# Gate choices multiplied by ranks on GpSimd, and gate parts, turns and fillers assigned to single beats of the first layer

**Trace summary.** One profiled execution on the slowest core, in us unless ns is written; L12 is line 12 of the kernel. 1 busy time (PEld: TensorE's weight loads), 2 busy tenths in 40 slices (PEclk: granted clock), 3 DMA queues, 4 the chain that ended last, 5 costly groups with the idle time before them and its releaser, 6 DMA issues.

```text
span 271.9 us, 4527 instructions; the slowest of 8 cores (269.6 to 271.9 us)
## 1 busy us (share of the span) xinstructions
PE 257.8 (95%) x1509; PEld 205.8 (76%) x1509; DVE 217.9 (80%) x622; ACT 157.3 (58%) x389; POOL 164.7 (61%) x118
## 2 busy tenths in 40 slices
PE   8979799897999999999999999999999999999983
PEld 7767576565676667788888888888888888888972
DVE  4988799799685536767987987987988888889476
ACT  2388597967769765735634644653653663655502
POOL 3497400513502750798597597687878959639982
PEclk9999799999999999999999999999999999999998
DMA  4700000020000201210201202112022003100000
GB/s 126 228 25 2 0 0 4 0 80 0 0 2 0 80 1 62 96 59 18 81 16 61 78 4 77 44 36 77 3 75 80 0 0 108 51 0 0 0 2 19
DMA packets 3480, 10.84 MB, mean 40 GB/s; under 512 B 385, under 2 KB 898, under 8 KB 3330
## 3 DMA queue, kind: packets, MB, share of 16 engines
q1 hardware_dynamic: 3312, 10.49, 12.1%
q10 hardware_dynamic: 146, 0.07, 0.1%
HBM read 10.43 MB, written 0.13 MB: 39 GB/s over the span
## 4 chain that ended last, share of the span: by engine, by line
PE 68%; DVE 15%; POOL 8%; issue 4%; ACT 3%; DMA 1%; POOLq 0%; DVEq 0%; ACTq 0%
PE psum L864 14%; PE psum L866 13%; PE psum L865 13%; PE psum L992 8%; PE psum L1079 5%; DVE max_pad L1267 5%; PE psum L1062 4%; PE psum L883 4%; PE psum L932 2%; POOL p_sum L438 2%; POOL wo_lo L395 2%; POOL part L421 1%; DMA x_all<-in_x 1%; PE psum L849 1%; POOL p_sum L441 1%
## 5 line engine op out<-in xcount | busy, mean ns | idle before, releaser
L622 ACT ACTIVATE prod<-psum,gates 128x128 f32<-128x128 f32 x192 | 54.8, 371 | 50.0 <-PE psum L866 50.0
L1292 DVE SCALAR_TENSOR_TENSOR v_f<-psum,gates,v_f 128x128 f32<-128x128 f32 x256 | 69.6, 342 | 6.0 <-PE psum L866 6.0
L864 PE MATMUL psum<-wv_hi,x_hi 128*128 128x512 f32 x128 | 56.3, 439 | 0.1
L866 PE MATMUL psum<-wv_lo,x_hi 128*128 128x512 f32 x128 | 50.5, 394 | 0.0
L865 PE MATMUL psum<-wv_hi,x_lo 128*128 128x512 f32 x128 | 50.3, 393 | 0.0
L1267 DVE TENSOR_REDUCE max_pad<-psum 128x1 f32<-128x1024 f32 x32 | 38.4, 1217 | 6.8 <-PE psum L883 6.4
L669 ACT ACTIVATE prob<-psum 128x512 f32<-128x512 f32 x64 | 34.7, 603 | 11.7 <-PE psum L1079 11.4
L1290 DVE TENSOR_SCALAR v_f<-psum,gates 128x128 f32<-128x128 f32 x64 | 19.5, 346 | 23.2 <-PE psum L866 22.6
L421 POOL TENSOR_TENSOR part<-prod 128x768 f32<-128x768 f32 x16 | 29.5, 1843 | 10.4 <-ACT prod L622 10.4
L390 POOL TENSOR_TENSOR wv_lo<-raw_v,wv_hi 128x1024 fp32r<-128x1024 f32 x8 | 19.2, 2403 | 23.9 <-ACT wv_hi L585 14.8
L438 POOL TENSOR_TENSOR p_sum<-prob 128x1024 f32<-128x1024 f32 x8 | 19.1, 2382 | 21.3 <-ACT prob L689 15.9
(11 more groups left out here) (167 smaller groups left out, 482.8 us busy)
## 6 DMA issues: line engine op xcount, KB each, us to landing
raw_v<-in_wv SPq DMA_DIRECT2D x8, 512.0 KB, 3.8
raw_o<-in_wo SPq DMA_DIRECT2D x7, 512.0 KB, 3.8
wqk_s<-in_wqk SPq DMA_DIRECT2D x1, 1024.0 KB, 6.5
x_all<-in_x SPq DMA_DIRECT2D x2, 256.0 KB, 3.5
raw_v<-in_wo SPq DMA_DIRECT2D x1, 512.0 KB, 5.7
w_in_s<-in_w_in SPq DMA_DIRECT2D x1, 256.0 KB, 5.0
out<-acc SPq DMA_DIRECT2D x1, 128.0 KB, 1.9
rest_s<-in_rest_in SPq DMA_DIRECT2D x1, 69.0 KB, 1.9
```

What stands on the lines that cost most here:

```text
L622: ins = act.activation(prod[:, t, e, :], bank[:, e * P:(e + 1) * P], ACT.Copy, scale=gates[:, col:col + 1])
L864: pe.matmul(bank, l_hi, r_hi, start=True, stop=False)
L866: return pe.matmul(bank, l_hi, r_lo, start=False, stop=True)
L1292: ins = dve.scalar_tensor_tensor(out=outs[side], in0=src, scalar=g, in1=outs[side], op0=ALU.mult, op1=ALU.add)
```

**Timings so far.**

| | before |
|---|---|
| median of 3 executions | 273.38 us (273.22 to 273.74) |
| the profiled execution's own time | 273.72 us |
| its span, slowest core (all cores) | 271.9 us (269.6 to 271.9 us) |
| TensorE busy, whole span | 257.8 us (95%) |
| VectorE, ScalarE, GpSimd busy | 217.9, 157.3, 164.7 us |
| TensorE busy in 40 to 50, 50 to 60, 60 to 70 us | 9.23, 9.52, 8.58 us |
| VectorE busy in the same stretches | 9.79, 8.29, 9.74 us |
| TensorE busy in 70 to 80, 80 to 90, 90 to 100, 100 to 110 us | 10.00, 9.88, 9.47, 10.00 us |

**Reference program.**

```python
xn = layernorm(x)
# first layer: 16 heads of 8, rotary q and k, biases
attn = softmax(scores / sqrt(8)); out1 = (attn @ v) @ wo.T + bo
# second layer: gates of the values and of the outputs
probs = sigmoid(xn @ sel.T).reshape(B, S, 8, 8)
vals, idx = top_k(probs, 2)
gate = (one_hot(idx) * (vals / clip(vals.sum(-1), 1e-9) * route_scale)[..., None]).sum(-2)
v   = einsum('bshep,bshe->bhsp', einsum('bsd,hedp->bshep', xn, v_w), gate_v)
att = softmax(einsum('bhqp,bhkp->bhqk', q, k) / sqrt(128))
ctx = einsum('bhqk,bhkp->bqhp', att, v)
out2 = einsum('bshep,hepd->bsd', ctx[:, :, :, None, :] * gate_o[..., None], o_w)
return x + out1 + out2
```

**Modification.** The product of each choice with the ranks (parts 3 and 9 of the gates) goes from VectorE to GpSimd, with a semaphore each way. The 13 gate parts, the second layer's fillers, the divisions, the key transposes and query projections, and ScalarE's roundings of the expert weights and of the tokens (`xs_hi`) get new beats. The transposes of the maxima (`turn_rows`) come ahead of the head products in their beat.

```diff
-EARLY, LATE, GATE_PACE = 17, 20, 1.15
+GATE_BEATS = [0, 0, 1, 2, 4, 5, 6, 7, 8, 9, 10, 12, 14]
+XS_BEAT = 9
...
-    before = [maxima[0], ("I", 6), maxima[1], ("W",), maxima[2], ("F", 0), maxima[3], ("F", 1), maxima[4],
-              ("K", 1, 0), maxima[5], ("K", 1, 1), maxima[6], maxima[7], ("rows", 0), maxima[8], ("Q", 0),
-              maxima[9]]
+    before = [maxima[0], ("I", 6), maxima[1], maxima[2], ("F", 0), maxima[3], maxima[4], ("F", 1), maxima[5],
+              ("K", 1, 0), ("W",), maxima[6], ("K", 1, 1), maxima[7], ("rows", 0), maxima[8], ("Q", 0), maxima[9]]
     rest = maxima[per + LEAD:]
     beside = [rest[b:b + 1] for b in range(BEATS)]
-    items = second_layer_order(0)
-
-    early = [item for item in items if item[0] == "A"]
-    for n, item in enumerate(early):
-        beside[EARLY + 2 * n].append(item)
-    late = [item for item in items if item[0] != "A"]
-    left = BEATS - LATE
-    for n, item in enumerate(late):
-        beside[LATE + n * left // len(late)].append(item)
-    for g in range(NG - 1):
-        beside[(g + 1) * NT + 2].insert(0, ("B", g))
-    for b, item in ((0, ("K", 2, 0)), (1, ("K", 2, 1)), (2, ("G", 3)), (5, ("K", 3, 0)), (7, ("Q", 1)), (8, ("K", 3, 1)), (11, ("Q", 2)), (14, ("Q", 3))):
+    for item, b in zip(second_layer_order(0), [20, 17, 21, 23, 19, 20, 25, 26, 22, 26, 29, 25, 29, 27]):
+        beside[b].append(item)
+    for g, b in enumerate([11, 18, 27]):
+        beside[b].insert(0, ("B", g))
+    for b, item in ((0, ("K", 2, 0)), (0, ("K", 2, 1)), (3, ("G", 3)), (7, ("K", 3, 0)), (9, ("Q", 1)), (10, ("K", 3, 1)), (11, ("Q", 2)), (14, ("Q", 3))):
         beside[b].append(item)
     return before, beside
 
...
-ROUNDS = {3: (0, 0), 7: (0, 1), 21: (1, 0), 23: (1, 1)}
+ROUNDS = {2: (0, 0), 10: (0, 1), 20: (1, 0), 25: (1, 1)}
...
         pool.tensor_tensor(x_lo[:, :], xt[:, :], x_hi[:, :], ALU.subtract).then_inc(x_split, 1)
         link(pool.tensor_tensor(xs_lo[:, :], xt[:, :], x_hi[:, :], ALU.subtract))
         pool.memset(xs_lo[0:1, :].bitcast(F32), 0.0).then_inc(x_split, 1)
-        pool.wait_ge(xs_hi_made, 1)
-        pool.memset(xs_hi[0:1, :].bitcast(F32), 1.0).then_inc(ones_put, 1)
 
         def split_v(h):
             pool.wait_ge(wv_hi_made, 2 * (h + 1) if h < 2 else h + 3)
...
             pool.wait_ge(st_freed, ST_AT["Q", 2 * k + 1] + 1)
             pool.tensor_tensor(q_lo[:, hs, :], q_f[:, hs, :], q_hi[:, hs, :], ALU.subtract).then_inc(q_split, 1)
 
+        def rank_choice(k, choice):
+
+            if k == 0:
+                pool.wait_ge(tables_loaded, 32)
+            pool.wait_ge(choice_made, k + 1)
+            c = choice[:, :].rearrange("p (c e) -> p c e", e=E2)
+            ranks = rank_s[:, :].rearrange("p (a e) -> p a e", a=1).broadcast_to([P, CELLS, E2])
+            pool.tensor_tensor(c, c, ranks, ALU.mult).then_inc(choice_ranked, 1)
+
+        rank_choice(0, oh1)
         split_queries(0)
         split_v(0)
+        rank_choice(1, oh2)
 
 
         def wide(a):
...
 
         def cube(a):
             return a.rearrange("p (c e) -> p c e", e=E2)
+
+        pool.wait_ge(xs_hi_made, 1)
+        pool.memset(xs_hi[0:1, :].bitcast(F32), 1.0).then_inc(ones_put, 1)
 
         pool.wait_ge(weights_made, 1)
         link(pool.tensor_tensor(cube(oh1[:, :]), cube(oh1[:, :]), wide(top[0][:, :]), ALU.mult))
...
                 find_chances()
             if item == ("I", NT - 2):
                 round_tokens(0)
-            if item == ("K", 1, 1):
-                round_tokens(1)
             if item[0] == "rows":
                 put_rows(0)
             if item[0] == "W":
...
             if b % NT == 0 and b:
                 move_output(b // NT - 1)
             beside(BESIDE[b])
+            if b == XS_BEAT:
+                round_tokens(1)
             if b % NT == ROWS_BEAT and b < BEATS - NT:
                 put_rows(b // NT + 1)
             if b in ROUNDS:
...
                 ins.then_inc(st_filled, 1)
             for item in BESIDE[b]:
                 work[item[0]](*item[1:])
+            if t == ROWS_BEAT and g < NG - 1:
+                turn_rows(g + 1)
             if b and b % 2 == 0:
                 head_products(b - 2)
                 head_products(b - 1)
-            if t == ROWS_BEAT and g < NG - 1:
-                turn_rows(g + 1)
         for items in STEPS:
             for item in items:
                 work[item[0]](*item[1:])
...
             return a.rearrange("p (c a) -> p c a", a=1)
 
         neg, one, two = cube(rest[:, :]), cube(oh1[:, :]), cube(oh2[:, :])
-        ranks = rank_s[:, :].rearrange("p (a e) -> p a e", a=1).broadcast_to([P, CELLS, E2])
 
         def choose(part, choice, best):
 
...
                 return dve.tensor_reduce(column(best[:, :]), neg, AX_X, ALU.max)
             if part == 1:
                 return dve.tensor_tensor(choice, neg, wide(best[:, :]), ALU.is_equal)
-            if part == 2:
-                return dve.tensor_tensor(choice, choice, ranks, ALU.mult)
             if part == 3:
                 return dve.tensor_reduce(column(top[2][:, :]), choice, AX_X, ALU.max)
             return dve.tensor_tensor(choice, choice, wide(top[2][:, :]), ALU.is_equal)
...
                 dve.wait_ge(xo_made, 1)
                 mark(dve.tensor_scalar(rest[:, :], rest[:, :], -1.0, -1.0, ALU.mult, ALU.add))
                 return
+            if n in (3, 9):
+                return
             settle()
-            if n < 6:
+            if n in (2, 8):
+                choose(1, one if n == 2 else two, top[0 if n == 2 else 1]).then_inc(choice_made, 1)
+            elif n < 6:
+                if n == 4:
+                    dve.wait_ge(choice_ranked, 1)
                 mark(choose(n - 1, one, top[0]))
             elif n == 6:
                 mark(dve.reciprocal(top[0][:, :], top[0][:, :]))
                 mark(dve.scalar_tensor_tensor(out=neg, in0=one, scalar=-3e38, in1=neg, op0=ALU.mult, op1=ALU.add))
             elif n < 12:
+                if n == 10:
+                    dve.wait_ge(choice_ranked, 2)
                 mark(choose(n - 7, two, top[1]))
-                if n == 9:
+                if n == 10:
 
                     then(dve.reciprocal(top[1][:, :], top[1][:, :]))
-                    mark(dve.tensor_tensor(top[3][:, :], top[0][:, :], top[1][:, :], ALU.add))
-                if n == 10:
+                    then(dve.tensor_tensor(top[3][:, :], top[0][:, :], top[1][:, :], ALU.add))
                     mark(dve.tensor_scalar(top[3][:, :], top[3][:, :], -1e-9, None, ALU.min))
                 if n == 11:
                     mark(dve.reciprocal(top[4][:, :], top[3][:, :]))
...
                 key_maxima(*item[1:])
             if n == shared:
                 share_rows(0)
-            if item[0] == "X" and n > shared + GATE_SKIP:
-                gate_part(part)
-                part += 1
         for b in range(BEATS):
             if b % NT == ROWS_BEAT + 1 and b // NT + 1 in SHARED:
                 share_rows(b // NT + 1)
             beside(BESIDE[b])
-            while part < GATE_PARTS and int((part - GATE_AHEAD) * GATE_PACE) <= b:
+            while part < GATE_PARTS and GATE_BEATS[part] <= b:
                 gate_part(part)
                 part += 1
         for s, items in enumerate(STEPS):
```

More of the change, by code:

```diff
@@ L56 @@
 SHARED = (0, 2, 3)
-EARLY, LATE, GATE_PACE = 17, 20, 1.15
-GATE_SKIP, GATE_AHEAD = 99, 0
+GATE_BEATS = [0, 0, 1, 2, 4, 5, 6, 7, 8, 9, 10, 12, 14]
+XS_BEAT = 9
 def second_layer_order(h):
@@ L301, in build @@
     pool_step, dve_step = sem("pool_step"), sem("dve_step")
+    choice_made, choice_ranked = sem("choice_made"), sem("choice_ranked")
     half_turned, out_half, far_weighed, far_summed = (sem("half_turned"), sem("out_half"), sem("far_weighed"),
```

**Estimate beforehand.** VectorE and TensorE together were to set the pace in beats 0 to 15, then TensorE to 110 us. About 3 us later maxima less 1 us gained gave 2 us more: 275.4 us, range 271.4 to 277.2 us.

**After the run.** The kernel now needs 1.0% more time.

The changed kernel takes 275.98 us (275.87 to 276.51, 4 runs) against 273.31 us before: 1.0100 of the time before, with a 95% interval of 1.0087 to 1.0113. It is slower by 2.7 us.

The account below looks back on a forecast made before the run.

Parts of the forecast that it names:

- A new wait in beat 10 that outweighs what the change saves: Gates' part 10 waits for GpSimd's second product: VectorE stands still some 5 us, against about 1.6 us taken off it.
- TensorE two fillers ahead and then blocked, the maxima for beat 16 about 3 us late: Behind VectorE's stop, TensorE blocks after two fillers; beat 16's maxima and shared rows come about 3 us later.
- What holds the product: ScalarE's rounding of the weights, moved from beat 7 to beat 10: Second rounding, done near 57.5 us, holds GpSimd's 2.4 us weight split, then the 1.3 us product, to about 61 us.
- A gain of 1 us beside the wait: Before and around the wait in beat 10, the change was to gain 1 us, set against the loss.
- Moving fillers among beats 17 to 31 brings little: After beats 0 to 15 TensorE is full to 110 us, so moving fillers there should bring little.
- A turn's 0.5 us: Earlier turn of the maxima, counted in full at 0.5 us only in the 271.3 us case where VectorE hardly waits.
- a loss of 3 us: Lateness of beat 16's maxima and shared rows, about 3 us, counted as time lost before beat 16.

**Why the prediction came out, and where its terms were off.**

The main cause of the outcome is one wait. GpSimd's second product with the ranks, 1.4 us long and ready to run at 52.4 us, stands in GpSimd's program behind the split of the queries and the split of the first expert weights. The first of these has its operand only at 53.9 us and the second at 56.8 us. So the product ends at 60.6 us, VectorE waits 5.8 us for it and TensorE 4.7 us for VectorE. With this one instruction moved ahead of the two splits and nothing else changed, the kernel took 268.74 us instead of 275.98 us, and 4.6 us less than before the change.

- *A new wait in beat 10 that outweighs what the change saves.* Right. The forecast was a stop of VectorE of some 5 us and part 10 near 61 us; the trace has 5.78 us and 60.74 us.
- *TensorE two fillers ahead and then blocked, the maxima for beat 16 about 3 us late.* The mechanism was right. The size was not: the shared rows for beat 16 come 4.6 us later (69.8 instead of 65.2 us), and the wait costs some 5 us of the time, the slower clock behind it not counted.
- *What holds the product: ScalarE's rounding of the weights, moved from beat 7 to beat 10.* This step missed. With the rounding alone back in beat 7 the kernel still took 275.22 us, and VectorE's wait only fell from 5.78 to 5.21 us. The split of the queries was left out of the chain: their projection moved from beat 7 to beat 9, and this split alone keeps GpSimd until 56.35 us.
- *The clock.* No term of the sum had it. TensorE's granted clock was 1.00 before the wait, fell to 0.50 during it and stayed there for four microseconds and more. With 22 otherwise useless products in the wait the clock stayed at 1.00 and the kernel took 273.79 us: the clock's fall cost 2.2 us. The Trainium skill ("TensorE: Matmul & The Clock Gate", Part 1) says that "the default state is throttled, and activity releases the throttle"; the trace agrees, with 0.50 after the 4.7 us in which TensorE had nothing to do.
- *A gain of 1 us beside the wait.* Mis-sized; it is 4.6 us. With the product taken first, the time went up by 2.2 us with both products on VectorE again (270.98 us), by 2.1 us with the old beats of the second layer's fillers, and by 0.6 us with the late turns. Each was measured alone; together they make 4.9 us, so the other new beats, which no run took back alone, bring little or cost some. The 2.2 us are not the products alone: with them on VectorE a later VectorE operation met GpSimd's split of the weights and took 2.33 instead of 0.20 us.
- *Moving fillers among beats 17 to 31 brings little.* This step missed: with the old beats there the kernel with the product taken first went from 268.74 to 270.82 us. The prediction read TensorE as full from 70 to 110 us. It was idle for 0.65 us in 75 to 110 us, and part of its busy time could be saved as well: between beat 16 and the end of the second layer's first step TensorE was busy for 48.20 us with the new beats and for 49.30 us with the old, over the same 357 products.
- *A turn's 0.5 us.* Right in size: with the maxima turned late again the kernel took 269.34 us, 0.6 us more, for all three turns together.

So the forecast, 275.4 us, was near 275.98 us because two errors cancelled, which was luck: it had a loss of 3 us where 7.2 us were lost, and a gain of 1 us where 4.6 us were gained.

**What to carry to other kernels.**

When work goes to another engine, look at what stands ahead of it in that engine's program and when each of those has its operands. An engine with 12 us of idle time ahead still delivered a 1.4 us product 7 us late, because it was to wait first for something else. And a change that shows one loss can hide a larger gain: before undoing it, move the one instruction that the wait names.

**What the runs showed of the hardware.**

- A stop of TensorE of 4.7 us cost 7.2 us: some 5 us for the wait and 2.2 us for the clock that stays at 0.50 after it. With 22 products of 2.9 us in all put into the stop, and 0.7 and 1.1 us of it left idle, the clock did not fall at all.
- The same product of a 128x640 tile with broadcast ranks takes 0.81 us on VectorE and 1.41 to 1.45 us on GpSimd, 1.7 to 1.8 times as long. The Trainium skill ("GPSIMD Engine Reference", 3.1 Elementwise) has 1.96 times for an addition of 2048 elements; here, at 640 elements, the measured ratio is a little lower. Off VectorE it paid all the same once nothing waited for it: with both products back there the kernel took 270.98 instead of 268.74 us, in part by what the next point tells.
- Operations of VectorE that start while GpSimd splits the weights (2.4 us) can take longer. A TENSOR_SCALAR of a 128x80 tile took 2.33 us, to the end of the split, where it takes 0.20 us with GpSimd idle; in the kernel before the change, a comparison of a 128x640 tile that started at 54.74 us, in a split of 53.13 to 55.52 us, took 1.47 instead of 0.82 us. VectorE's maxima read from PSUM took their 1.2 us beside the splits too. No run tests the cause.
